# Top layers regrouped, P's second half issued earlier, and another split of layer 2's fields in a DLRM tower

**Profiler page.** One profiled execution on the slowest core, in us unless ns is written; L12 is line 12 of the kernel. 1 busy time (PEld: TensorE's weight loads), 2 busy tenths in 40 slices (PEclk: granted clock), 3 DMA queues, 4 the chain that ended last, 5 costly groups with the idle time before them and its releaser, 6 DMA issues.

```text
span 454.0 us, 6859 instructions
## 1 busy us (share of the span) xinstructions
PE 417.9 (92%) x2416; PEld 278.9 (61%) x2416; DVE 325.2 (72%) x524; ACT 226.7 (50%) x439; POOL 303.7 (67%) x324
## 2 busy tenths in 40 slices
PE   4348788899979999999999999999999999999997
PEld 1124445566646666766667666766666666666796
DVE  2576877888787778788878878788778886488400
ACT  1325545555554555455565556554555565455423
POOL 5777777777777777777777777777777777740000
PEclk9758998999999999999999999999999999999999
DMA  7221222200000000000000000000000000000000
GB/s 202 66 49 33 55 59 54 53 8 7 8 7 9 6 8 6 8 7 9 7 8 8 6 8 8 8 6 8 7 8 8 9 6 8 7 6 1 1 1 2
DMA packets 17804, 8.90 MB, mean 20 GB/s; under 512 B 6565, under 2 KB 16938, under 8 KB 17770
## 3 DMA queue, kind: packets, MB, share of 16 engines
q0 software_dynamic: 10240, 2.58, 6.4%
q1 hardware_dynamic: 7530, 5.88, 4.6%
HBM read 8.43 MB, written 0.00 MB: 19 GB/s over the span
## 4 chain that ended last, share of the span: by engine, by line
POOL 62%; issue 20%; PE 15%; DMA 1%; ACT 1%; DVE 0%; POOLq 0%
POOL emb L324 62%; PE l_ps L412 4%; PE x_ps L366 2%; PE prod_ps L396 2%; PE x_ps L361 1%; PE z_ps L438 1%; PE l_ps L438 1%; PE x_ps L363 1%; PE x_ps L362 1%; PE z_ps L338 1%; PE z_ps L433 1%; DMA emb<-in_tables,rows_at 0%; PE x_ps L373 0%; DMA idx<-in_ids 0%; PE prod_ps L382 0%
## 5 line engine op out<-in xcount | busy, mean ns | idle before, releaser
L324 POOL DMA_INDIRECT emb<-in_tables,rows_at x320 | 303.5, 948 | 99.9 <-issue 97.2
L692 DVE TENSOR_TENSOR z_ps<-z_ps,first 128x512 f32<-128x512 f32 x160 | 108.7, 698 | 62.9 <-PE z_ps L338 57.1
L704 DVE TENSOR_TENSOR low<-z_ps,high 128x512 fp32r<-128x512 f32 x128 | 88.1, 688 | 10.1 <-ACT high L559 7.1
L559 ACT CAST high<-z_ps 128x512 fp32r<-128x512 f32 x128 | 74.9, 588 | 37.3 <-DVE z_ps L692 37.0
L412 PEld LDWEIGHTS l_ps<-prod,w_sb 128*128 128x128 f32 x624 | 76.3, 191 | 22.3 <-issue 22.0
L412 PE MATMUL l_ps<-prod,w_sb 128*128 128x128 f32 x624 | 84.8, 282 | 0.0
L366 PE MATMUL x_ps<-products,ws_a 128*128 128x512 f32 x128 | 65.7, 596 | 0.0
L361 PE MATMUL x_ps<-high,ws_h 128*128 128x512 f32 x128 | 61.8, 483 | 0.0
L396 PE MATMUL prod_ps<-xb,x1t 64*128 64x160 f32 x512 | 52.6, 325 | 6.6 <-ACT prod L580 4.6
L338 PE MATMUL z_ps<-x,select 64*128 64x512 bf16 (+1 forms) x224 | 50.4, 391 | 6.0 <-DVE small L699 4.1
L580 ACT COPY prod<-prod_ps 128x640 f32<-128x640 f32 x64 | 44.4, 693 | 16.4 <-PE prod_ps L396 16.0
(11 more groups left out here) (61 smaller groups left out, 377.4 us busy)
## 6 DMA issues: line engine op xcount, KB each, us to landing
emb<-in_tables,rows_at POOLq DMA_INDIRECT x320, 2.3
w_sb<-in_w SPq DMA_DIRECT2D x3, 640.0 KB, 4.7
weights<-in_wt SPq DMA_DIRECT2D x2, 512.0 KB
w_sb<-in_w SPq DMA_DIRECT2D x1, 576.0 KB, 4.3
select_f<-in_select SPq DMA_DIRECT2D x1, 512.0 KB, 3.5
ws_a<-in_w0a SPq DMA_DIRECT2D x1, 448.0 KB, 4.7
ws_b<-in_w0b SPq DMA_DIRECT2D x1, 448.0 KB, 6.7
dense_f<-in_dense SPq DMA_DIRECT2D x1, 384.0 KB, 7.2
```

Of the source, the lines that this page charges most:

```text
L324: pool.indirect_dma_start(emb[0:rows, s % EMBS, j, :], None, tables, bass.IndirectOffsetOnAxis(ap=rows_at[0:rows, s, j:j + 1].bitcast(U32) ...
L559: nc.scalar.copy(by_batch(high[:, i % len(SPLIT), :]), product(c)).then_inc(split_high, 1)
L692: nc.vector.tensor_tensor(to, product(c), by_batch(first[:, s % 2, :]), ALU.mult).then_inc(made, 1)
L704: nc.vector.tensor_tensor(by_batch(low[:, i % len(SPLIT), :]), product(c), by_batch(high[:, i % len(SPLIT), :]), ALU.subtract).then_inc(sp ...
```

**Timings so far.**

- median of 3 runs: 457.47 us (456.6 to 457.5)
- the profiled execution's own time: 455.83 us
- its span: 454.0 us
- TensorE matmul busy: 417.9 us (92%)
- VectorE busy: 325.2 us (72%)
- GpSimd busy: 303.7 us (67%)
- ScalarE busy: 226.7 us (50%)
- chain that ended last: POOL 62%, issue 20%, PE 15%, others 3%

**Task.**

```python
e = jnp.stack([tbl_f[ids[:, f]] for f in range(39)], axis=1)      # 1024 x 39 x 16
...
for W in weights:                                                 # [W0, W1], 128 outputs each
    mi = Xi.shape[1]
    z = jnp.einsum('bmd,bnd->bdmn', X0, Xi)
    z = z.reshape(z.shape[0], z.shape[1], M0 * mi)
    Xi = jnp.einsum('bdp,po->bod', z, W)
    res.append(Xi)
z = jnp.sum(jnp.concatenate(res, axis=1), axis=-1)                # 1024 x 256
h = jnp.concatenate([z, dense_ctx], axis=1)
h = jnp.maximum(h @ W_top1 + b_top1, 0.0)                         # 272 -> 512
h = jnp.maximum(h @ W_top2 + b_top2, 0.0)                         # 512 -> 256
y = h @ W_top3
```

**Change tried.** Groups 4 and 5, a pair whose seven blocks all ran in step 28, become two single units: group 4 in step 24, group 5 in step 28. The pair (2, 3), until now four blocks in step 20 and three in step 24, runs all seven in step 20. `top_bank` takes as many columns as the unit has, and ScalarE's wait ahead of writing `outs` follows the new units. P's second half is issued ahead of layer 1's first chunk, and no longer behind it and fill 3. Layer 2's 13 fields of a step are split 5, 5, 3 over its fills in place of 5, 6, 2.

```diff
-L2_FIELDS = (5, 6, 2)
+L2_FIELDS = (5, 5, 3)
...
-TOPS = [((0, 1), {12: 4, 16: 3}), ((2, 3), {20: 4, 24: 3}), ((4, 5), {28: 7}), ((6,), {}), ((7,), {})]
+TOPS = [((0, 1), {12: 4, 16: 3}), ((2, 3), {20: 7}), ((4,), {24: 7}), ((5,), {28: 7}), ((6,), {}), ((7,), {})]
 TOP_FILLS = {4: (0, 1, 3, 5), 3: (0, 1, 3), 7: range(7)}
...
-            return l2_ps[:, 2 * GB:4 * GB] if TOPS[u][1] else z_ps[(MLP * u + i) % 2][:, 0:GB]
+            return l2_ps[:, 2 * GB:(2 + len(TOPS[u][0])) * GB] if TOPS[u][1] else z_ps[(MLP * u + i) % 2][:, 0:GB]
+
+        def unit_of(g):
+
+            return [g in groups for groups, _ in TOPS].index(True)
...
                 fill(s, 2)
+                if s:
+                    multiply_layers(s - 1, 1)
                 layer1(s, 0)
                 fill(s, 3)
-                if s:
-                    multiply_layers(s - 1, 1)
                 layer1(s, 1)
...
-                if g in (2, 4, 6):
-                    act.wait_ge(mlp_done, MLP * (g // 2 - 1) + MLP1)
+                if g >= 2:
+                    act.wait_ge(mlp_done, MLP * unit_of(g - 2) + MLP1)
```

More of the change, by code:

```diff
@@ L508, in _ @@
             end = STEPS - 1
-            top_layers(3, 0)
+            top_layers(4, 0)
             turn_x1(end)
-            top_layers(3, 1)
+            top_layers(4, 1)
             multiply_layers(end, 0)
-            top_layers(3, 2)
+            top_layers(4, 2)
             multiply_layers(end, 1)
-            top_layers(3, 3)
+            top_layers(4, 3)
             layer2(GROUPS - 1, 0, 13)
-            top_layers(3, 4)
+            top_layers(4, 4)
             layer2(GROUPS - 1, 13, 26)
-            top_layers(3, 5)
+            top_layers(4, 5)
             layer2(GROUPS - 1, 26, NF)
-            top_layers(3, 6)
+            top_layers(4, 6)
             for i in range(MLP):
-                top_layers(4, i)
+                top_layers(5, i)
         @block.scalar
@@ L648, in _ @@
             end = STEPS - 1
-            end_top(3, 0)
+            end_top(4, 0)
             copy_x1t(end)
-            end_top(3, 1)
+            end_top(4, 1)
             copy_prod(end, 0)
-            end_top(3, 2)
+            end_top(4, 2)
             copy_prod(end, 1)
             for i in range(3, MLP - 1):
-                end_top(3, i)
+                end_top(4, i)
             copy_outs(GROUPS - 1)
-            end_top(3, MLP - 1)
+            end_top(4, MLP - 1)
             for i in range(MLP):
-                end_top(4, i)
+                end_top(5, i)
         @block.vector
```

**Predicted.** Gathers set the pace for most of the run, then TensorE is never idle from step 20 on; +2.2 - 0.7 - 0.3 + 0.6 = +1.8 us. Predicted 459.0 us, between 457.2 and 460.8 us.

**After the run.** The edit cost 1.2% of the run time.

The changed kernel takes 462.42 us, median of 4 runs (461.28 to 463.4), against 457.09 us for the kernel before beside it (456.6 to 457.5): a ratio of 1.0116, 95% interval 1.0096 to 1.0136. It is 5.3 us slower. The profiled execution of the changed kernel took 461.28 us with a span of 459.5 us, so the two traces differ by 5.5 us of span.

A forecast was written before the change was run, and what follows sets the result against it.

The forecast's parts named there:

- The pace: Most of the run: gathers at 12.5 us a step set it; TensorE's 5.1 us of lag behind step 28 sets the end.
- The earlier half of P was to cost 0.6 us: Step 16, with nothing in fill 2: P's second half waits for the first half's copy, an estimated 0.6 us lost.
- The regrouping was to cost +2.2 us: Top layers: one pair turned into two singles adds an estimated 2.2 us, two units of 5.5 against 8.85.
- 0.7 us of waits: Steps 24 and 28: their idle moments and one wait inside step 28 are recovered, some 0.7 us.
- 0.3 us of changes between kinds of matmul: TensorE: changes between kinds of matmul are recovered, 0.3 us.
- The way to the other side: Last 12 steps: 0.2 us of switching saved in each, step 28's halved load counts, giving 456.2 us; chance of faster 0.14.

**Why the prediction was wrong.**

The forecast was slower, 459.0 us with a range up to 460.8 us; it is slower, but by 5.3 us and not by 1.5. (The prediction's sum of +1.8 us on the 457.47 us that it started from would be 459.3 us.) The direction held; the size of one cost did not.

**Main cause.** The 5.3 us have two parts of about the same size. Putting P's second half ahead of layer 1's first chunk costs 2.8 us, as TensorE there waits 1.49 us in step 12 and 1.03 us in step 16 for ScalarE's copy of the first half: with that order alone undone the changed kernel takes 459.65 us in place of 462.42, and undoing it in steps 12 and 16 alone does the same (459.73 us). The regrouping of the top layers, seven pair blocks in step 20 and single units in steps 24 and 28, costs another 2.8 us: alone on the kernel before it takes 459.88 us against 457.06. The new split of layer 2's fields costs nothing that the runs can show.

**The pace.** The prediction had the gathers set the pace until the top layers put TensorE behind them. GpSimd's 320 gathers do take 12.5 us a step in both kernels, and in the changed kernel TensorE is 143.90 us busy of the 144.35 us from step 20 to step 31, so that what is lost there or just ahead of it reaches the end. But the changed kernel fell behind in step 12 already. A detail of the working: with four gather periods from 321.32 to 371.51 us, three more lead to 409.1 us and not 408.9, so that step 31 of the kernel before was 4.9 us behind and not 5.1.

**The earlier half of P was to cost 0.6 us, in step 16.** This is the step that failed. The trace shows 2.1 us lost in step 12 and 1.5 us in step 16. With these 3.6 us in place of 0.6 the prediction's sum of +1.8 us would be +4.8. Three things were missed.
- Step 12 was left out, without a reason given. The steps behind it can't make its loss up. From step 12 to step 16 the kernel before took 49.8 us, with the gathers due every 12.5 us: some 0.3 us of room in four steps. The changed kernel made up just that, from 2.54 to 2.28 us behind.
- The copy that P's second half waits for was priced from a layer-2 step. There it began 1.1 us behind the first half, and even that was set by a cast that had waited 0.83 us for a gather. In a step with top blocks ScalarE has the ReLU of a block, a cast and the cast of the gathered rows ahead of the copy, in that order. It began 1.3 us behind the first half in step 16 and 1.8 us in step 12, and TensorE waited 1.03 and 1.49 us. The trace of the kernel before had both numbers (1.3 and 1.8 us), at no cost, as TensorE had other work there. The Trainium skill says, in "PSUM — Partial Sum Buffer", section "Engine vs sequencer instructions", that ScalarE's queue is strictly first in, first out and that matmuls start in program order. By that rule a copy is only as early as all that stands ahead of it; the trace agrees, with the copy of step 12 starting at 180.79 us, 1.8 us behind its half.
- A second wait hangs on the first. The second copy stands behind ScalarE's work on fill 3's block, which TensorE now reaches later, and the turn of the fields waits for that copy: 0.53 us more in step 12, 0.22 us in step 16.

That it is this wait, and not the order as such, is shown by moving a top block into the gap: with the new order kept and the blocks of step 12 in fills 0, 1, 2, 5 in place of 0, 1, 3, 5, and those of step 16 in fills 0, 1, 2 in place of 0, 1, 3, the kernel took 459.55 us, the same as with the old order. And with the old units, which leave that gap empty in steps 20 and 24 as well, the new order alone made the kernel 6.0 us slower (463.01 us); each of the four steps added 1.5 to 1.6 us in its trace. ScalarE's own order was left as it was in every run, so what an earlier place of the copy in its queue would give is not shown.

**The regrouping was to cost +2.2 us for one pair turned into two single units, less 0.7 us of waits and 0.3 us of changes between kinds of matmul.** That makes +1.2 us; the trace shows +1.7 us from step 20 to step 31. The waits came back as forecast, 0.8 us: steps 22 and 23 took 0.34 us less, steps 26 and 27 took 0.17 us less, and the two steps over which a pair's seven blocks are spread took 30.10 us in place of 30.37. The rest is then +2.5 us. The prices held: a pair takes 3.3 us more than a single unit (30.1 us for two steps against 26.8), and 8.85 - 5.5 is 3.35. The 0.3 us for fewer changes did not come: a layer-2 step takes 12.13 us in either order. By the medians of the runs the regrouping costs 2.8 us, 1 us more than in the traces from step 20 on; where that last microsecond lies was not settled. Each trace is one execution, and at step 8 the traces of the changed kernel and its variants lie 1.0 to 4.2 us behind that of the kernel before.

The reading behind those numbers was wrong, though it gave about the right size. It took the cost from one pair split in two. But with the groups still in pairs, and only the three blocks of step 24 moved up into step 20, the kernel took 459.36 us, 2.3 us slower than before, and 3.3 us in its trace from step 20 on. So the cost is there without any split. Splitting the other pair as well took 1.5 us off in the traces (1.8 us lost from step 20 on with the regrouping alone); the medians, 459.36 and 459.88 us, don't tell the two apart. A step without blocks and fields is not 3.1 us shorter than one with 13 fields, as I had reckoned: step 24 took 12.48 us in place of 12.14, with 1.5 us of waits for copies and products and then 3.5 us of matmuls at the lower clock, and at the full clock such a step still took 11.45 us (step 8 of the changed kernel). Blocks put into such a step fill waits, so the first of them cost little; taken away they save little. Four blocks in step 20 and three in step 24 used both steps' waits.

**The way to the other side** was that P's second half next to layer 2's matmuls would save 0.2 us in each of the last 12 steps. Layer-2 steps of 12.13 to 12.15 us before and 12.12 to 12.13 us after rule it out.

**What to carry to other kernels.**

An instruction moved ahead on one engine needs its producer's result earlier: read where the copy that it waits for stands in the other engine's queue, and do so in each kind of step, not only in the commonest. Work in a gap between two dependent matmuls is worth its place even if it belongs to nothing there: a top block of 1 us, moved from behind P's second half to between the halves, took away a wait of 1.5 us. When work is moved out of a step, ask first what waits it was filling; a step whose engine was full may shrink by much less than the work that left.

**What the runs showed of the hardware.**

TensorE's granted clock fell to its lower level (1.2 in place of 2.4 GHz) within steps that had no layer-2 and no top work, behind waits of only 0.35 to 1.5 us each. In step 8 of the kernel before with P's order alone changed, TensorE waited 0.68, 0.35, 0.44 and 1.48 us within 5 us; from then on matmuls of 0.40 us took 0.63 for 3.5 us (timeline of TensorE):

```profile
132.36 0.81 PE L396 MATMUL prod_ps<-xb,x1t 64*128 64x160 f32 x8 [1.48 <-ACT prod L580]
133.10 0.77 PE L361 MATMUL x_ps<-high,ws_h 128*128 128x512 f32 x1
133.67 0.63 PE L362 MATMUL x_ps<-high,ws_l 128*128 128x512 f32 x1
...
136.81 0.39 PE L333 MATMUL z_ps<-x,select 128*128 128x512 bf16 x1
```

In the kernel before with all seven blocks of the pair (2, 3) moved to step 20, it fell in step 24 behind waits of 0.68, 0.35 and 0.44 us, and with the regrouping alone it fell in step 8 behind the same three. But step 8 kept the full clock (1.00) in the kernel before, with the same three waits and one of 1.10 us behind them, and in the changed kernel, with the same three and one of 0.54 us. So like waits stood ahead of a fall in some traces and of none in others; what decides it is not shown here. The Trainium skill says in "TensorE: Matmul & The Clock Gate", section "What's actually happening", that the clock gate goes by how busy TensorE has been recently. The trace of the kernel with seven blocks in step 20 and none in step 24 agrees, with the mean clock of step 24 at 0.86 and that of the full step ahead of it at 1.00; step 8 of the changed kernel doesn't show it, with 9.42 us busy of 11.45 at a clock of 1.00.
